# Spreading the weight centring evenly, gathering two expert choices of 13 sequences plainly, and taking the statistics of half of x later

### What does this kernel compute?

```python
xn = layernorm(x)
# causal linear attention, 16 heads of 8: q, k = elu(.)+1
num, den = causal_sums(q, k, v)
attn = (num / max(den, 1e-6)) @ W_out.T
# mixture of experts: 32 experts, the best 4 of each token
t = rmsnorm(xn) * norm_scale
vals, idx = top_k(t @ gate_w.T + gate_b, 4)
w = softmax(vals)
h = swiglu(t @ w1[e].T + b1[e])          # for each chosen expert e
ffn = sum_e w[e] * (h @ w2[e].T + b2[e])
out = x + attn + xn + ffn
```

### Which lines change?

Three things. Centring: one pair of experts per routing step from step 2 on, in both groups, and the last two pairs after the routing. Gathers: choices 0 and 1 (`APART = 2`, was 3) are gathered plainly for sequences 3 to 15 (was 8 to 15); sequences 3 to 7 use `xr` as their place, so GpSimd waits for all scatters before its first gather. Statistics: those of the last two quarters of x are taken in the pause, not at the ends of steps 0 and 1.

```diff
-APART = 3
+APART = 2
-        def kept(s, k):
-            return W[:, ds((s - GSEQ) * (APART * L) + k * L, L)]
+        def kept(s, k, second):
+            if second:
+                return W[:, ds((s - GSEQ) * (APART * L) + k * L, L)]
+            return xr[:, ds((s - EARLY) * (APART * L) + k * L, L)]
...
+                if pair_of == 0:
+                    for h in range(GROUPS):
+                        for u in range(2):
+                            pool.wait_ge(scattered[h][u], 16 * TPS * TOPK * GSEQ // 2)
...
-                        apart = g and k < APART
+                        apart = s >= EARLY and k < APART
...
-            def centred(s, u, c):
-                k = (s - GSEQ) * 2 + c
+            def centred(k, B):
                 act.wait_ge(w1_done, k + 1)
-                act.activation(two_experts(k), GB[u].rearrange("p (n c) -> p n c", n=2), ACT.Copy).then_inc(w1_ready, 1)
+                act.activation(two_experts(k), B.rearrange("p (n c) -> p n c", n=2), ACT.Copy).then_inc(w1_ready, 1)
...  in ScalarE's step
-                if g:
-                    centred(s, u, 0)
+                if g or not isinstance(s, int) or s >= SLOTS:
+                    centred(s - SLOTS, GB[u])
                 if after:
                     act.wait_ge(norm_done, s + 2)
                     norm(res_tile(s + 1), s + 1, NB, ONER)
-                if g:
-                    centred(s, u, 1)
...  in TensorE's gate
-                if g and (not isinstance(s, int) or s >= GSEQ + SLOTS):
-                    pe.wait_ge(w1_ready, (s - (GSEQ + 1)) * 2)
+                if not isinstance(s, int) or s >= 2 * SLOTS:
+                    pe.wait_ge(w1_ready, s - 3)
...  in TensorE's step
-                if g:
-                    for c in range(2):
-                        k = (s - GSEQ) * 2 + c
-                        if c:
-                            pe.wait_ge(w1_ready, k)
-                        pe.matmul(GB[u].rearrange("p (n c) -> p n c", n=2), centre[:], two_experts(k),
-                                  start=True, stop=True).then_inc(w1_done, 1)
+                if g or not isinstance(s, int) or s >= SLOTS:
+                    centre_weights(s - SLOTS, GB[u])
...  after the routing, before the early attention
+            for k in range(SEQS - SLOTS, NE // 2):
+                pe.wait_ge(w1_ready, k - 1)
+                centre_weights(k, GB[k % 2])
             pe.wait_ge(w1_ready, NE // 2)
...  on VectorE
-            def first_step(g, s, u, before, after):
-                choose(g, s, u, before, after)
-                if isinstance(s, int) and s < SLOTS:
-                    measure(s + 2)
             def pause():
                 last_places(SLOTS - 1, SLOTS - 1)
+                for n in range(2, XLOADS):
+                    measure(n)
                 scales(1)
...
-            route(first_step, dve.Fori, tables, pause)
+            route(choose, dve.Fori, tables, pause)
...  in attention: parts for sequences 3 to 15, two each; the third add is gone
-                    if parts and r == 0:
-                        add_part(s - 1, 1 - u, 2)
```

More of the change, by code:

```diff
@@ L466, in _ @@
                                 pool.indirect_dma_start(
-                                    out=kept(s, k)[:, t * E:(t + 1) * E], out_offset=None, in_=yd[g][:, :],
+                                    out=kept(s, k, s >= GSEQ)[:, t * E:(t + 1) * E], out_offset=None, in_=yd[g][:, :],
                                     in_offset=where).then_inc(added[u], 16)
@@ L645, in early @@
                 act.wait_ge(fin_step, first + count)
+            for k in range(SEQS - SLOTS, NE // 2):
+                centred(k, GB[k % 2])
             early(0, EARLY)
@@ L677, in turn_xn, with gate @@
                 m.then_inc(tr_done, 1)
-            def gate(g, s, u):
+            def gate(s, u):
                 pe.wait_ge(xnT_ready, ready(s))
                 pe.wait_ge(mask_ready, since(s, 1))
-                if g and (not isinstance(s, int) or s >= GSEQ + SLOTS):
-                    pe.wait_ge(w1_ready, (s - (GSEQ + 1)) * 2)
+                if not isinstance(s, int) or s >= 2 * SLOTS:
+                    pe.wait_ge(w1_ready, s - 3)
                 for t in range(TPS):
@@ L687, in gate, with centre_weights @@
                 m.then_inc(gate_done, 1)
+            def centre_weights(k, B):
+                pe.wait_ge(w_loaded, 16)
+                pe.matmul(B.rearrange("p (n c) -> p n c", n=2), centre[:], two_experts(k), start=True, stop=True
+                          ).then_inc(w1_done, 1)
             def step(g, s, u, before, after):
-                if g and isinstance(s, int) and s == GSEQ:
-                    pe.wait_ge(w_loaded, 16)
                 if after > 1:
@@ L694, in step @@
                 if after:
-                    gate(g, s + 1, 1 - u)
+                    gate(s + 1, 1 - u)
                 pe.wait_ge(mask_ready, s + 1)
@@ L737, in _ @@
                 turn_xn(s, s)
-            gate(0, 0, 0)
+            gate(0, 0)
             route(step, pe.Fori, tables)
@@ L1302, in finish @@
                 elif parts:
-                    dve.wait_ge(part_step, (s - GSEQ) * APART + APART)
+                    dve.wait_ge(part_step, (s - EARLY) * APART + APART)
                 else:
@@ L1306, in finish, with add_part, sequence @@
                 TT(cols(xres, s, L), kvb[:, 1, :], cols(xres, s, L), ALU.add).then_inc(fin_step, 1)
-            def add_part(s, u, k):
+            def add_part(s, u, k, second):
                 if k:
-                    dve.wait_ge(part_step, (s - GSEQ) * APART + k)
+                    dve.wait_ge(part_step, (s - EARLY) * APART + k)
                 else:
                     dve.wait_ge(added[u], (s - u) * (16 * TPS * TOPK // 2) + 16 * TPS * TOPK)
-                TT(cols(xres, s, L), cols(xres, s, L), kept(s, k), ALU.add).then_inc(part_step, 1)
-            def sequence(s, u, before, more, parts=False):
+                TT(cols(xres, s, L), cols(xres, s, L), kept(s, k, second), ALU.add).then_inc(part_step, 1)
+            def sequence(s, u, before, more, parts=False, second=False):
                 outer(s, u, 0)
@@ L1319, in sequence @@
                 if parts:
-                    add_part(s - 1, 1 - u, 0)
+                    add_part(s - 1, 1 - u, 0, second)
                 dve.wait_ge(kc_done, s + 1)
@@ L1325, in sequence @@
                 if parts:
-                    add_part(s - 1, 1 - u, 1)
+                    add_part(s - 1, 1 - u, 1, second)
                 dve.wait_ge(s_done, s + 1)
@@ L1375, in _ @@
             with dve.Fori(2, GSEQ // 2) as i:
[L1376 to L1380, removed]
                 sequence(i * 2, 0, True, True, True)
                 sequence(i * 2 + 1, 1, True, True, True)
-            sequence(SEQS - 2, 0, True, True, True)
-            sequence(SEQS - 1, 1, True, False, True)
+            sequence(GSEQ, 0, True, True, True)
+            sequence(GSEQ + 1, 1, True, True, True, True)
+            with dve.Fori(GSEQ // 2 + 1, SEQS // 2 - 1) as i:
+                sequence(i * 2, 0, True, True, True, True)
+                sequence(i * 2 + 1, 1, True, True, True, True)
+            sequence(SEQS - 2, 0, True, True, True, True)
+            sequence(SEQS - 1, 1, True, False, True, True)
             for k in range(APART):
-                add_part(SEQS - 1, 1, k)
+                add_part(SEQS - 1, 1, k, True)
             normalise(SEQS - 1)
```

### Where does the old version spend its time?

How to read it: one execution, slowest core, us unless ns; L and a number is a source line. 1 busy time by engine, 2 the same in 40 slices (tenths; PEclk the granted TensorE clock), 3 DMA queues, 4 the chain that set the end, 5 groups by cost and what they waited for, 6 DMA issues and landing times.

```text
span 867.0 us, 18280 instructions
## 1 busy us (share of the span) xinstructions
PE 675.9 (78%) x4346; PEld 552.2 (64%) x4346; DVE 684.2 (79%) x1994; ACT 371.5 (43%) x1035; POOL 620.5 (72%) x516
## 2 busy tenths in 40 slices
PE   0425466769969999997999999799999495986966
PEld 0324333347759999996899898477777264754644
DVE  5789955748859999894899998699888495977955
ACT  2758667521117777674676777311111020111100
POOL 0177777777777777625888888888887878788770
PEclk9999999999999999997999999999999698997978
DMA  8622333362416777766888887433332232323220
GB/s 293 262 90 111 118 135 126 126 217 95 137 65 188 235 235 247 230 186 156 202 201 204 202 215 177 95 65 62 63 67 76 43 96 37 70 72 65 73 34 25
DMA packets 118173, 116.89 MB, mean 135 GB/s; under 512 B 16400, under 2 KB 100848, under 8 KB 118000
## 3 DMA queue, kind: packets, MB, share of 16 engines
q1 hardware_dynamic: 79728, 78.62, 29.7%
q0 software_dynamic: 38400, 37.78, 19.8%
HBM read 59.52 MB, written 56.82 MB: 134 GB/s over the span
## 4 chain that ended last, share of the span: by engine, by line
POOL 41%; PE 24%; issue 14%; DVE 8%; ACT 5%; DMA 4%; SPq 2%; ACTq 1%; DVEq 0%; POOLq 0%
POOL xres L470 28%; POOL W L466 12%; PE kvb L715 4%; PE kvb L757 3%; PE ob L766 3%; PE bank L757 3%; DMA xin<-expert_rows 2%; ACT xn L484 2%; PE kvb L685 2%; PE bank L748 1%; DVE es L1266 1%; PE bank L676 1%; DVE es L1273 1%; PE bank L820 1%; SPq L347 1%
## 5 line engine op out<-in xcount | busy, mean ns | idle before, releaser
L443 POOL DMA_INDIRECT expert_rows<-xr,sidx x256 | 256.5, 1002 | 119.5 <-issue 81.6
L470 POOL DMA_INDIRECT xres<-expert_out,gidx x160 | 256.9, 1606 | 70.3 <-issue 48.2
L466 POOL DMA_INDIRECT W<-expert_out,gidx x96 | 106.9, 1114 | 31.3 <-issue 31.3
L577 ACT ACTIVATE es<-ob,xin 128x128 f32<-128x128 f32 x320 | 100.1, 364 | 67.0 <-PE ob L766 63.6
L1195 DVE COPY es<-W 128x384 f32 x320 | 106.3, 373 | 8.3 <-issue 5.4
L820 PE MATMUL bank<-es,cst 128*128 128x512 f32 x192 | 106.2, 647 | 8.2 <-DVE es L1249 8.2
L757 PE MATMUL kvb<-es 128*128 128x128 f32 x640 | 99.6, 279 | 0.9 <-DVE es L1195 0.3
L766 PE MATMUL ob<-es 128*128 128x128 f32 x640 | 98.3, 277 | 0.8 <-DVE es L1211 0.8
L757 PE MATMUL bank<-es 128*128 128x128 f32 x640 | 98.5, 277 | 0.0
L1266 DVE TENSOR_TENSOR es<-bank,es 128x512 f32<-128x512 f32 x128 | 85.9, 680 | 4.4 <-PE bank L820 4.3
L1203 DVE TENSOR_SCALAR es<-bank 128x256 f32<-128x256 f32 x160 | 67.0, 419 | 27.9 <-PE bank L757 25.3
(11 more groups left out here) (159 smaller groups left out, 1231.6 us busy)
## 6 DMA issues: line engine op xcount, KB each, us to landing
xin<-expert_rows SPq DMA_DIRECT2D x320, 80.0 KB
expert_out<-es SPq DMA_DIRECT2D x40, 512.0 KB
W<-weights SPq DMA_DIRECT2D x1, 6144.0 KB, 19.4
expert_rows<-zeros SPq DMA_DIRECT2D x66, 80.0 KB, 18.4
spill<-xc SPq DMA_DIRECT2D x16, 320.0 KB, 2.2
expert_rows<-xr,sidx POOLq DMA_INDIRECT x256, 2.3
xc<-spill SPq DMA_DIRECT2D x16, 256.0 KB, 2.9
out<-xres SPq DMA_DIRECT2D x16, 256.0 KB, 3.3
```

What stands on the lines that cost most here:

```text
L443: pool.indirect_dma_start(out=xs[g][:, :], out_offset=bass.IndirectOffsetOnAxis(ap=sidx[:, n:n + 1], axis=0), in_=row(s * TPS + t, 0, ROW) ...
L466: pool.indirect_dma_start(out=kept(s, k)[:, t * E:(t + 1) * E], out_offset=None, in_=yd[g][:, :], in_offset=where).then_inc(added[u], 16)
L470: pool.indirect_dma_start(out=xres[:, (s * TPS + t) * E:(s * TPS + t + 1) * E], out_offset=None, in_=yd[g][:, :], in_offset=where, compute ...
L577: m = act.activation(yo[q][:, h * E:(h + 1) * E], YB[q % 2][:, h * E:(h + 1) * E], ACT.Copy, scale=xin[q][:, ds(es[h] + (h * ROW + E), 1)])
```

### How long did it take before?

| what | value |
|---|---|
| time, median of 3 runs | 865.08 us (863.02 to 865.52) |
| profiled execution | 868.86 us, span 867.0 us |
| busy: PE / DVE / ACT / POOL | 675.9 / 684.2 / 371.5 / 620.5 us |
| POOL's share of the chain that ended last | 41% |
| scatters (L443), 256 | 256.5 us busy, 1002 ns each |
| statistics of 8 tiles of x on VectorE (L979), a quarter of x is 16 | 1.86 to 1.91 us |
| copy of one centred pair back into `W` (L507, ScalarE) | 0.61 us |
| first wait of TensorE for `tabs_ready` over, attention projections begin | 180.79 us |
| last gather (L470) issued / span's end | 832 / 867 us |

### What was expected?

One chain sets the end: routing, early attention, experts of group 0, then GpSimd's gathers and one sequence of attention. 865.1 + 10 (routing) - 4 (gathers) - 0.7 (add) = 870 us, 864 to 876 in 8 cases of 10.

### Did it help?

Change in run time: +0.61%.

| | before | changed |
|---|---|---|
| median, 17 runs each | 864.93 us (862.54 to 867.14) | 869.50 us (865.24 to 878.17) |
| ratio to before, 95% interval | | 1.0061 (1.0042 to 1.0081) |
| span of the profiled execution | 867.0 us | 869.9 us |

The change makes the kernel slower by 0.6%.

The account below looks back on a forecast made before the run.

Parts of the forecast that it names:

- one loop through TensorE and ScalarE: Routing steps: transpose of the weights, ScalarE's normalised copies, TensorE's transposes and gate; every step with one centring estimated at 8.9 us.
- The other way out that the prediction named: Routing: one centring fits a step's slack, group 0 stays near 7 us, about 850 us; faster by over 0.3% got 0.12.
- +11.5: Routing, group 0: five intervals grow by 2.2 us each and the table behind them waits 0.5 us.
- -11 with the end in it: Routing, group 1: five intervals shrink about 1.25 us, the last two about 1 each; the last step's second centring, 2.7, goes.
- +4.9: Behind the routing: the two centrings there stand in front of the attention and add 4.9 us.
- the third quarter's: Statistics: free before, during ScalarE's wait for a spill of 6.76 us; in the pause not free, about +4.4 us.
- the forecast's 4 us: Gathers on GpSimd: 8 more plain ones, about 1.44 us each against 1.91 for an adding one, give about -4 us.
- the missing add of the last sequence: Last sequence of attention: one add less gives -0.7 us.
- the gather at 832 us: End of the kernel: GpSimd gathers without a pause until 832 us; one sequence of attention follows.
- the routing's delay: Routing: ends about 10 us later, and so do the experts of group 0, delaying the gathers one for one.

### Why was the prediction right, and what in it was off?

**The main cause.** The changed kernel is slower because the routing phase, which everything behind waits for, ends 7.4 us later (the attention's first projection at 188.15 us instead of 180.79), while the gathers give back less: 4 us in the same pair of profiles. The new placing of the centring makes 3.6 us of that delay and the moved statistics 3.8. Timed by themselves, the centring gave a ratio to before of 1.0030 (1.0002 to 1.0059), the statistics 1.0031 (1.0005 to 1.0058), the two together 1.0069 (1.0043 to 1.0095), and the gathers 0.9945 (0.9915 to 0.9975). In the pair of profiles these terms make up 2.9 of the 4.6 us by which the medians differ; the rest is open, as said below.

**A step is one loop, and a centring costs in it what ScalarE waits.** The prediction took a routing step as one loop through TensorE and ScalarE and put every step with one centring at 8.9 us. It is 8.7 to 8.8 us, against 6.7 without and about 10.2 with two. The centring's copy back into `W` stood ahead of the normalised copies in ScalarE's order, with 1.54 us of idle time before it, spent waiting for the centring's matmul. With that copy alone moved behind the first normalising the step fell to 7.2 to 7.5 us, the projection came 16.4 us earlier, and the whole kernel took 854.5 us, ratio to before 0.9843 (0.9810 to 0.9876); no work was taken away. The Trainium skill (TensorE: Matmul & The Clock Gate, "Architectural detail: the array is 16× 32×32, not 1× 128×128") says that ScalarE's queue is a strict FIFO. The trace agrees: for 1.54 us ScalarE does not start the normalising that stands next, and starts it when the copy is out of the way. The other way out that the prediction named, that one centring fits into a step's slack and the kernel takes about 850 us, did not come true in this order of ScalarE's work; with the copy moved it nearly does.

**Why evening out loses.** A first centring in a step costs 2.0 to 2.1 us (6.7 to 8.75), and a second one about 1.45 us (8.75 to 10.2), because the second one's matmul runs under ScalarE's normalising: in the kernel before ScalarE is idle for 1.53 us ahead of the first copy into `W` and for 0.82 us ahead of the second. Spread out, more steps pay the dear first centring. Measured between the transposes of the steps: group 0 up by 11.2 us, group 1 down by 9.4, the end of the routing down by 2.7 for the second centring that is gone, and up by 4.5 for the two that stand behind it with nothing beside them. That is +3.6 us; the prediction's terms for the same (+11.5, -11 with the end in it, +4.9) gave +5.4. Its gain in group 1 was too small by about 1.1 us: the five longer intervals gave back 1.2 to 1.6 us each, not 1.25, and the last two 1.4 and 1.15, not 1 each.

**The statistics.** The prediction said that the third quarter's were free, as ScalarE waited for a spill at that time, and that in the pause they cost 4.4 us. Step 2 came 3.8 us later in the changed kernel and 3.3 us later with the statistics moved alone, where the time was 869.06 us against 865.88. What the move bought, a first scatter at 34 instead of 38 us, was worth nothing: the last scatter is issued at 373 us, and the first gather waits for the experts of group 0 until 406.

**The gathers.** 8 more of the 256 are plain, and the prediction gave that 4 us, at 1.91 us for an adding and 1.44 for a plain one. After the change the means are 1.91 and 1.44 again. The stretch of gathers fell by 3.9 us in the pair of profiles, and with the gathers changed alone the kernel took 862.04 us against 865.88. The size is less sure than that looks. Over all profiles the stretch was 434.1, 431.2, 432.2 and 433.2 us in the four kernels with the gathers of before, and 430.2, 430.6, 432.9 and 430.8 in the four with the new ones, 1.5 us apart on average. That the pair of before and changed shows the forecast's 4 us is in part luck.

Nor did the missing add of the last sequence earn the 0.7 us that the prediction gave it. What follows the last gather on the chain fell from 34.6 to 33.8 us in the pair, but it was 34.1, 33.8 and 33.9 us in the three other kernels that still had the add, against 33.8 to 33.9 in the three others without it. And the prediction took the gather at 832 us for GpSimd's last, with one sequence of attention behind it. It is the last that the chain waits for; four more, for sequence 15, run until 841.8 us beside the attention.

**The terms that were mis-sized** are those of the routing's delay: about 10 us in the prediction, 7.4 in the profile. Of the difference 1.1 us lie in group 1, 0.6 in the statistics, 0.4 in the two centrings at the end and 0.3 in group 0. By the prediction's own way with the sizes of this pair the sum is 865.1 + 7.4 - 3.9 - 0.8 = 867.8 us. The median is 869.5. So the forecast of 870 is nearer to the median than its terms deserve, and that is luck.

**What stays open** is the difference between 867.8 and 869.5. Three products of ratios can stand for the whole change: the three parts timed alone give 1.0006, the two routing parts together times the gathers 1.0014, and the even centring times the changed kernel with the old centring (0.9987, 0.9965 to 1.0009) 1.0017. The whole has 1.0061 (1.0042 to 1.0081). Each product has an uncertainty of about 0.4 to 0.5% each way, so they reach the whole's interval only with their upper ends. All three lie under it, which points to a cost of up to 0.5% that shows only when the even centring and the new gathers stand together; no run shows it clear of noise, and none rules it out.

The clock does not explain it as far as the runs show. The changed kernel's runs spread over 13 us, those of before over 4.6 beside it and over 9.8 in another set. Seven of the 17 runs of the changed kernel had a mean granted TensorE clock of 0.945 of full speed or more, and they average 868.0 us; the other ten average 872.3. A mean below 0.945 is commoner with the even centring, in 21 of 37 runs of the four kernels that have it, against 11 of 62 of the others. But for the kernel before the same split gives 865.8 and 866.4 us (15 and 6 runs), and for centring and statistics together 873.1 and 872.5 (3 and 3). In the profile of the even centring alone the granted clock was 0.50, the lower level of 1.2 GHz, from 150 to 185 us, and a step there took 8.8 us (150.99 to 159.81), as long as in the changed kernel at 1.00, the level of 2.4 GHz.

### What carries over to other kernels?

Before work is spread evenly over steps, ask what the first piece costs in a step and what the second costs beside it; pieces that cover each other's waits are cheaper together. Where an engine takes its instructions in order, the place of a wait can be worth more than the count of operations: moving one copy behind 1.64 us of independent work made the routing 16.4 us shorter, more than any of the three parts of this change moved. Work that fills a wait, like the third quarter's statistics here, is free only where it stands. And a difference of half a per cent is compared by ratios to a kernel timed beside it: the kernel before had medians of 864.9, 865.9 and 867.7 us in three sets.

### What did the runs show of the hardware that was not expected?

An indirect DMA on GpSimd that adds takes it 1.61 us on average, a plain one 1.11 to 1.13, each with 0.3 us of issue. In the changed kernel the plain ones took 1152 ns into `W` and 1088 ns into the former `xr`. And stretches of the same instructions differ between executions by more than this change is worth: from the attention's first projection to the first gather the profiles took 217.4 us (before), 217.7 (changed), 219.5 (even centring alone) and 213.8 (even centring and moved statistics together). These are kernels that differ elsewhere, and what makes the difference was not found.
